# Another order of the items, one-head peeks and moved table loads in the middle of a decoder kernel

**Profile.** How to read it: one execution, slowest core, us unless ns; L and a number is a source line. 1 busy time by engine, 2 the same in 40 slices (tenths; PEclk the granted TensorE clock), 3 DMA queues, 4 the chain that set the end, 5 groups by cost and what they waited for, 6 DMA issues and landing times.

```text
span 397.7 us, 9561 instructions
## 1 busy us (share of the span) xinstructions
PE 354.4 (89%) x3232; PEld 209.3 (53%) x3232; DVE 310.6 (78%) x870; ACT 265.8 (67%) x594; POOL 163.3 (41%) x269
## 2 busy tenths in 40 slices
PE   5889999999989889987797979999889899989994
PEld 5765444454444468775286833444444444447564
DVE  5678889989998277976467676898988997479995
ACT  2426888888878757767406755887777887765751
POOL 6744653565200023445008264157677422370001
PEclk9989999999999999999998977999999999999999
DMA  6423243124330000002000220311311300000003
GB/s 217 128 61 106 71 115 81 45 61 115 86 138 2 2 0 3 0 2 65 15 2 21 61 60 23 82 42 42 80 37 49 82 2 3 2 1 2 1 2 105
DMA packets 36054, 20.00 MB, mean 50 GB/s; under 512 B 4150, under 2 KB 35046, under 8 KB 36006
## 3 DMA queue, kind: packets, MB, share of 16 engines
q1 hardware_dynamic: 34982, 17.81, 16.8%
q10 hardware_dynamic: 896, 1.31, 0.9%
q0 software_dynamic: 128, 0.26, 0.3%
HBM read 5.58 MB, written 1.05 MB: 17 GB/s over the span
## 4 chain that ended last, share of the span: by engine, by line
PE 66%; DVE 12%; ACT 6%; issue 6%; POOL 4%; DMA 3%; SPq 2%; ACTq 1%; POOLq 0%; DVEq 0%
PE pv_ps L1382 15%; PE s_ps L1336 14%; DVE negmax_sb L967 4%; PE s_ps L1439 4%; PE prep_ps L1292 3%; PE s_ps L1345 3%; PE s_ps L1675 3%; ACT probT_sb L663 3%; PE out_ps L1494 2%; PE s_ps L1462 2%; PE prep_ps L1296 2%; PE s_ps L1522 2%; PE prep_ps L1319 2%; PE out_ps L1413 2%; SPq L471 2%
## 5 line engine op out<-in xcount | busy, mean ns | idle before, releaser
L967 DVE TENSOR_REDUCE negmax_sb<-s_ps 128x2 bf16<-128x512 f32 x256 | 164.3, 690 | 35.9 <-PE s_ps L1345 35.0
L663 ACT ACTIVATE probT_sb<-s_ps 128x512 f32<-128x512 f32 x256 | 143.5, 597 | 33.7 <-PE s_ps L1336 30.8
L1336 PE MATMUL s_ps<-stack_sb 63*128 63x256 bf16 x512 | 90.7, 276 | 11.6 <-DVE negmax_sb L967 4.6
L1345 PE MATMUL s_ps<-stack_sb 62*128 62x256 bf16 x512 | 88.5, 278 | 4.7 <-DMA stack_sb<-parts_sb 2.7
L1382 PE MATMUL pv_ps<-probT_sb,v_aug_sb 128*32 128x256 f32 x1024 | 70.0, 392 | 0.5 <-ACT probT_sb L663 0.5
L1336 PEld LDWEIGHTS s_ps<-stack_sb 63*128 63x128 bf16 x512 | 31.0, 94 | 68.5 <-ACT probT_sb L663 38.0
L514 POOL TENSOR_SCALAR rstd_sb<-mv_sb 128x2 f32<-128x2 f32 x32 | 7.2, 225 | 99.5 <-DVE mv_sb L943 99.2
L1382 PEld LDWEIGHTS pv_ps<-probT_sb,v_aug_sb 128*32 128x32 f32 x1024 | 27.0, 110 | 26.1 <-issue 13.7
L1345 PEld LDWEIGHTS s_ps<-stack_sb 62*128 62x128 bf16 x512 | 30.1, 95 | 10.5 <-DVE negmax_sb L967 4.8
L686 ACT ACTIVATE qkf_sb<-prep_ps,b_qkv_sb 128x256 f32<-128x256 f32 x56 | 23.9, 472 | 13.4 <-PE prep_ps L1296 13.4
L1204 DVE SCALAR_TENSOR_TENSOR late_sb<-late_sb,level_sb,k_inv_sb 8x256 f32<-8x256 f32 x49 | 23.2, 474 | 1.8
(11 more groups left out here) (206 smaller groups left out, 640.2 us busy)
## 6 DMA issues: line engine op xcount, KB each, us to landing
stack_sb<-parts_sb SPq DMA_DIRECT2D x186, 64.0 KB, 2.1
x_all_sb<-x SPq DMA_DIRECT2D x4, 256.0 KB, 3.0
ctxT_sb<-ctxT ACTq DMA_DIRECT2D x2, 512.0 KB, 7.2
f_w_sb<-f_w SPq DMA_DIRECT2D x2, 512.0 KB, 3.7
out<-x_all_sb SPq DMA_DIRECT2D x4, 256.0 KB, 2.4
d_w_sb<-d_w SPq DMA_DIRECT2D x2, 320.0 KB, 3.7
w_att_sb<-w_att SPq DMA_DIRECT2D x2, 256.0 KB, 4.3
stack_sb<-maxrow_sb ACTq DMA_DIRECT2D x32, 4.0 KB
```

Of the source, the lines that this page charges most:

```text
L663: act.activation(probT[:, c % 8], s2_ps[c % 2][:, :, :], ACT.Exp, scale=DH ** -0.5).then_inc(exp_ready, 1)
L967: dve.tensor_reduce(negmax[:, n % 2, :, max_column(max_head(h))], first_bank(c)[:, :, :], axis=AX.X, op=ALU.max, negate=True).then_inc(max ...
L1336: i = pe.matmul(s2_ps[c % 2][:, k, :], stack[rows, s3, 1, h // 2, k * P:(k + 1) * P], stack[rows, s3, 0, h // 2, :], start=True, stop=True)
L1345: i = pe.matmul(first_bank(c)[:, k, :], stack[rows, s3, 0, hp, k * P:(k + 1) * P], stack[rows, s3, 1, hp, :], start=True, stop=True)
```

**Starting point.**

| | before |
|---|---|
| median of 3 runs, us | 396.74 (395.98 to 398.53) |
| profiled execution, us | 399.54 |
| its span, us | 397.7 |
| mean granted TensorE clock | 0.978 |
| TensorE busy | 354.4 us, 89% |
| VectorE busy | 310.6 us, 78% |
| ScalarE busy | 265.8 us, 67% |
| GpSimd busy | 163.3 us, 41% |
| chain that ended last, by engine | TensorE 66%, VectorE 12%, ScalarE 6%, issue 6%, GpSimd 4%, DMA 3% |

**Reference program.**

```python
x = x + attn16(ln(x))                 # 16 heads of 8, self attention, key scale 1/sqrt(8)
x = x + xattn1(ln(x), ctx)            # one head of 128, keys and values from ctx     (CROSS)
x = x + experts(ln(x))                # per token; changes rows 0..511 only, see below
x = x + causal1(ln(x))                # one head of 128, causal mask                   (CAUSAL)
x = x + xattn16(ln(x), ctx, ctx)      # 16 heads of 8, with output projection          (LAST)
x = x + light(x) + routed_heavy(x)    # 50 rounds of coordinate descent, top 128 of 256 rows

def experts(x):                       # w1 128x1024, w2 1024x128; the expert numbers only order the rows
    h = gelu(x_flat[token_idx] @ w1, approximate=True)
    return zeros.at[token_idx].add(w_sorted[:, None] * (h @ w2))
```

**Patch.**

- The list of the middle is reordered: CROSS 3 before CROSS 1, CAUSAL 3 before CROSS 6, and LAST 3 before CAUSAL 5. FFN_STEP becomes the step of CAUSAL 5, one place later, with both LAST 2 and LAST 3 ahead of it.
- The peeks go one head at a time: one behind each up product, and two inside each row tile's down products, at the places of PEEK_AT. From the third head on, a head waits only for the maximum that used its bank two heads before.
- At FFN_STEP ScalarE first runs a gelu on eight values that nothing reads, and the step's exps come behind the eight gelus. In the steps behind a LAST item the exps come ahead of the copies of the next projection.
- The layer-norm statistics and the normalisation of the experts' rows are done in halves, over four steps in place of two.
- The statistics of item 24 (`EXPERTS_OUT`) are taken in the step of the experts, in front of those of item 25; the norm of the first item prepared in the steady steps is taken earlier (its statistics in the last middle step, its reciprocal root before the split of LAST 4, its application at head 0).

```diff
--- before.py
+++ after.py
@@ -75,13 +75,15 @@
 SELF = (0, 2)
 
 CROSS, CAUSAL, LAST = 1, 2, 3
-MIDDLE = ((CROSS, 2), (CROSS, 0), (CROSS, 1), (CROSS, 3), (CROSS, 4), (CAUSAL, 2), (CROSS, 5), (CROSS, 6), (CAUSAL, 3), (CROSS, 7),
-          (LAST, 2), (CAUSAL, 4), (CAUSAL, 5), (LAST, 3), (CAUSAL, 6), (CAUSAL, 7), (CAUSAL, 0), (CAUSAL, 1), (LAST, 4))
+MIDDLE = ((CROSS, 2), (CROSS, 0), (CROSS, 3), (CROSS, 1), (CROSS, 4), (CAUSAL, 2), (CROSS, 5), (CAUSAL, 3), (CROSS, 6), (CROSS, 7),
+          (LAST, 2), (CAUSAL, 4), (LAST, 3), (CAUSAL, 5), (CAUSAL, 6), (CAUSAL, 7), (CAUSAL, 0), (CAUSAL, 1), (LAST, 4))
 WORK = tuple((0, b) for b in range(B)) + MIDDLE + tuple((LAST, b) for b in (5, 6, 7, 0, 1))
 MID_END = B + len(MIDDLE)
 IS_MID = tuple(l in (CROSS, CAUSAL) for l, b in WORK)
 LAST_AT = tuple(n for n in range(len(WORK)) if WORK[n][0] == LAST)
-FFN_STEP = B + 12
+FFN_STEP = B + 13
+EXPERTS_OUT = B + 16
+PEEK_AT = ((3, 7), (3, 7), (3, 7), (1, 4))
 LAST_ITEM = MID_END - 2
 
 BUSY = {(-3, 0): 10, (-3, 5): 2, (-3, 9): 4, (-1, 4): 3, (-1, 10): 3,
@@ -618,6 +620,7 @@
                         if layer(n - 3) == LAST:
                             split(pool, many(n - 3))
                     value_bias(LAST_ITEM)
+                    rstd_step_(item(B + AHEAD_C))
                     split(pool, B + 2)
                 for n in range(lo, lo + B):
                     if n == 0:
@@ -628,7 +631,7 @@
                         load_first_keys()
                         clear_stack(2)
                         rstd_step_(2)
-                    elif 3 <= n < B or n == B + AHEAD_C:
+                    elif 3 <= n < B:
                         rstd_step_(item(n))
                     add_bias(n)
                     if lo == B and n >= lo + 5:
@@ -812,12 +815,15 @@
                         if i == B:
                             u_copy(B - 1)
                         if i == FFN_STEP:
+                            act.activation(expo_f[:, :], minus_half[0:B, 0:1], ACT.Gelu_apprx_tanh)
                             f_xnT_copy()
+                        if layer(i - 1) == LAST and i != FFN_STEP:
+                            softmax_exps(i)
                         for n in ahead(i, 1):
                             qk_copy(n)
                         if i == B:
                             oT_copy(B - 1)
-                        if IS_MID[i]:
+                        if IS_MID[i] and layer(i - 1) != LAST:
                             softmax_exps(i)
                         for n in ahead(i, 1):
                             if layer(n) == CAUSAL:
@@ -831,6 +837,7 @@
                                 place_max(B, hf)
                         if i == FFN_STEP:
                             expert_gelus(0, NF)
+                            softmax_exps(FFN_STEP)
                 kv_done = 0 if lo == 0 else B
 
                 for i in steps_of(lo):
@@ -1022,21 +1029,22 @@
                                                  op0=ALU.mult, op1=ALU.add)
                 i.then_inc(x_mid, 1)
 
-            def f_norm_stats():
+            def f_norm_stats(tiles):
                 dve.wait_ge(x_mid, max(mid(place_of(CROSS, b)) for b in range(FT // NT)) + 1)
-                for k in range(FT):
+                for k in tiles:
                     dve.bn_stats(f_stats[:, k, :], x_all[:, k, :]).then_inc(f_stats_ready, 1)
-                dve.wait_ge(f_stats_ready, FT)
-                for k in range(FT):
+                dve.wait_ge(f_stats_ready, tiles[-1] + 1)
+                for k in tiles:
                     dve.bn_aggr(f_mv[:, k, :], f_stats[:, k, :]).then_inc(f_mv_ready, 1)
 
-            def f_apply():
+            def f_apply(tiles):
                 dve.wait_ge(f_rstd_ready, 2)
-                for k in range(FT):
+                for k in tiles:
                     dve.tensor_scalar(f_xn[:, k, :], x_all[:, k, :], f_mv[:, k, 0:1], f_rstd[:, k:k + 1],
                                       ALU.subtract, ALU.mult).then_inc(f_xn_ready, 1)
+
+            def f_weights():
                 dve.wait_ge(f_in, 48)
-
                 dve.tensor_tensor(f_wsum[:, :], f_ew[:, :, 0], f_ew[:, :, 1], ALU.add).then_inc(f_wsum_ready, 1)
 
             def f_residual(k):
@@ -1112,12 +1120,22 @@
                                 row_max(B, H // 2 + 2 * k)
                                 row_max(B, H // 2 + 2 * k + 1)
                                 f_residual(k)
+                        if i == FFN_STEP:
+                            ln_stats(EXPERTS_OUT)
                         for n in (ahead(i, 3) if i == B else []) + ahead(i, 4):
-                            ln_stats(n)
+                            if n != EXPERTS_OUT:
+                                ln_stats(n)
+                        if i == MID_END - 1:
+                            ln_stats(item(B + AHEAD_C))
+                        if i == FFN_STEP - 7:
+                            f_norm_stats((0, 1))
                         if i == FFN_STEP - 6:
-                            f_norm_stats()
+                            f_norm_stats((2, 3))
                         if i == FFN_STEP - 5:
-                            f_apply()
+                            f_apply((0, 1))
+                        if i == FFN_STEP - 4:
+                            f_apply((2, 3))
+                            f_weights()
 
                 for i in steps_of(lo):
                     x = prepared(i, lo)
@@ -1126,7 +1144,7 @@
                         ln = x if lo else i + 3
                         if lo == B and h == 10 and prepared(i + 1, lo):
                             ln_stats(prepared(i + 1, lo))
-                        if (lo == 0 and h == 0 or (i, h) == (B, 1)) and ln is not None and ln not in (1, 2):
+                        if lo == 0 and h == 0 and ln is not None and ln not in (1, 2):
                             ln_stats(ln)
                             if ln == 0:
                                 ln_stats(1)
@@ -1136,8 +1154,9 @@
                         if has(i + 1, lo):
                             row_max(i + 1, h)
                         if (i, h) == (B, 0):
+                            ln_apply(ln)
                             residual_one(LAST_ITEM)
-                        if h == at(lo, 2, 3) and ln is not None and ln != 1:
+                        if h == at(lo, 2, 3) and i != B and ln is not None and ln != 1:
                             ln_apply(ln)
                             if ln == 0:
                                 ln_apply(1)
@@ -1439,16 +1458,15 @@
                     pe.matmul(up_bank(c), d_w1[:, f, :], xrT[:, 2 * S * q:2 * S * (q + 1)],
                               start=True, stop=True).then_inc(d_h_psum, 1)
 
-            def peek_scores(j):
-
-                if j == 0:
+            def peek_scores(h):
+
+                if h == 0:
                     wait_stacked(pe, B)
                     pe.wait_ge(v_ready, v_count(FFN_STEP + 1))
-                else:
-                    pe.wait_ge(max_ready, H * B + 2 * j)
-                for k in range(NT):
-                    for h in (2 * j, 2 * j + 1):
-                        scores_for_max(B, h, k)
+                if h >= 2:
+                    pe.wait_ge(max_ready, H * B + h - 1)
+                for k in range(NT):
+                    scores_for_max(B, h, k)
 
             def scores_one(n):
 
@@ -1521,7 +1539,10 @@
                 for f in range(NF):
                     i = pe.matmul(expert_bank(k), f_hT[:, f, k * P:(k + 1) * P], f_w2[:, f, :],
                                   start=(f == 0), stop=(f == NF - 1))
-                i.then_inc(f_y_psum, 1)
+                    if f == NF - 1:
+                        i.then_inc(f_y_psum, 1)
+                    if f in PEEK_AT[k]:
+                        peek_scores(NF + 2 * k + PEEK_AT[k].index(f))
 
             for lo in MANY:
                 if lo == B:
@@ -1571,10 +1592,8 @@
                             expert_ready()
                             for f in range(NF):
                                 expert_up(f)
-                                if f % 2:
-                                    peek_scores(f // 2)
+                                peek_scores(f)
                             for k in range(FT):
-                                peek_scores(NF // 2 + k)
                                 expert_down(k)
                 prep_free = (qk_ready, 2 * MID_END) if lo else None
                 kv_done = 0 if lo == 0 else B
```

**Predicted.** It took TensorE to set the pace in the middle steps of single-head items, its idle time being what can be won: 2.7 + 0.9 + 1.5 + 1 + 1 - 1.5 = 5.6 us, giving 391.0 us, range 386.5 to 396.0.

**Outcome.** About level: a run takes 0.49% less time than it did.

The changed kernel takes 396.53 us (median; 392.82 to 398.66), the one before 398.18 us in the same series: a ratio of 0.9951 (0.9927 to 0.9975), about 2 us faster where 5.6 us were forecast. Executions of one kernel differ by some 4 us with the mean granted clock (for the changed one 392.8 us at 0.997, 396.9 at 0.987), and the profiled ones lie apart (399.54 us for the kernel before, 398.66 for the changed one, but 390.32 and 392.47, the shortest of theirs, for the kernels of the first and the fourth experiment), so a profiled execution is good for what happens in its stages, not for its end.

The account below looks back on a forecast made before the run.

Parts of the forecast that it names:

- peeks of one head are worth 0.9 us: Turn from up to down: one-head peeks need no pair of maxima, so some 0.9 of 1.29 us goes.
- The wait for the stacked keys: Experts' step: one more sixteen-head step ahead fills TensorE's 2.70 us wait for stacked keys; about 2.7 us can go.
- The stop and the low clock behind the experts: Behind the experts: the second item's split moves ahead of them; 1.5 us of idling and 1 us of low clock return.
- The price ahead of the experts: Ahead of the experts: the split slows VectorE, a 1.48 us wait comes a second time; experts begin about 1.5 us later.
- its case of 399 us: Experts and steps behind: stalls only move, the clock drops elsewhere, spread normalisation delays the keys; it ends at 399 us.
- The first steady step: First steady step: normalisation statistics come earlier, so the granted clock of 0.60 may rise, say 1 us gained.

Follow-up runs that it names:

- the first: The changed kernel with the peeks put back in pairs of heads at their old places, all else still changed: 392.21 us, 0.9851 of the kernel before.
- the fourth experiment: The kernel before with only the new item order, experts one step later and item 24's statistics in the experts' step: 394.34 us, ratio 0.9931.
- the kernel with doubled peeks: The changed kernel with each one-head peek's two products issued twice in a row, same result: 397.49 us in its one execution.

**Why the prediction was wrong.**

The main cause of the small gain, 2 us where 5.6 were forecast, is the one-head peeks: they hold TensorE longer than the peeks in pairs of heads. With them put back in pairs and all else changed, the kernel takes 392.21 us, 0.9851 of the time before; with them 0.9951. Added alone to the kernel before, they make it 1.0156 of its time.

- **The step that failed: that peeks of one head are worth 0.9 us, because they "need no pair of maxima" at the turn from up to down.** The wait at the turn did shrink, from 1.39 to 0.37 us, about as forecast. But the sum priced only the wait and has no term for TensorE's own time. A peek of one head holds TensorE for 0.32 us, as long as one of two heads, and each of the eight extra peeks also delays the experts' product around it. Two ups with their peeks went from 2.24 to 2.76 us and a row tile's downs alike, which is 8 x 0.52 = 4.2 us. So the stage from the first peek to the last down product went from 17.8 to 21.9 us, and the next step begins right behind it. (In this stage the second up, now behind the first peek, adds about the 1 us that the turn gave.) The term was 0.9 us of gain and should have been a loss: 4.2 us less the 1.0 of the turn by the traces, 4 us by the time of the kernel with pairs.
- **The wait for the stacked keys, 2.7 us to go by one more 16-head step ahead of the experts: right.** The wait is not in the new trace, and the first peek begins 52.3 us after the start of the middle, 52.1 before, with a step of about 3 us more ahead of it. The new order alone gave 0.9931 of the time before, 2.7 us (1.4 to 4.1); that this is the size of the term is luck, as the run holds the terms behind and ahead of the experts and waits of its own too.
- **The stop and the low clock behind the experts, 2.5 us to come back: right.** The stop of 2.02 us is gone, and the steps there run at a granted clock of 1.00 where it had been 0.83 and 0.74, in the one profiled execution of each. From the last down product to the norm of the first steady step the changed kernel needs 22.2 us where it was 27.1; without the step of about 3 us that has moved away, that is about 2 us.
- **The price ahead of the experts, 1.5 us for a second wait of 1.48 us for normalised rows: wrong.** Each kernel has one such wait ahead of the experts. Beside the second item's split VectorE normalised nothing; its next pair of normalising instructions came behind that split and took 0.60 us. What the trace has instead is a granted clock of 0.57 in the four microseconds behind the one stop, where it was 1.00 before. That made the same work 1.7 us longer (184.99 to 191.70 us, against 182.18 to 187.23 in the kernel with pairs, at 1.00). So the low clock did move ahead of the experts, as the forecast feared in its case of 399 us, but not in every execution and without undoing the gain.
- **The first steady step, 1 us from earlier statistics: not shown.** From its norm to the coordinate descent the changed kernel took 118.9 us against 121.5, with the granted clock at 0.83 where it was 0.60. But with the new order alone, which leaves the earlier statistics out, that stretch took 118.3 us with the clock at 1.00, as it did with all of the change but the one-head peeks. So the gain there goes with the clock, and no run shows that the change raised it.

The other terms make 5.6 - 0.9 = 4.7 us of gain, and the kernel that has all parts but the one-head peeks gained 1.49% of 398 us, 5.9 us (4.1 to 7.8): the rest of the sum held as a whole, though not each of its terms.

**What to carry to other kernels.**

Filling a wait with small products is priced in the engine that runs them: where two groups of small products run side by side on halves of the array, as here, splitting them loses that overlap and doubles the switches. Here that cost 0.52 us for each of eight groups, and 1.0 us of waiting was bought with it. Before splitting such a group, read from the trace how long a whole group and a half group hold the engine between its large neighbours. And where a change has several parts, the time of each alone shows what the sum hides: here one part cost 4 of the 6 us that the others brought.

**What the runs showed of the hardware.**

Two 62-row bf16 products on opposite halves of the rows run together: of a pair's four, two began at 193.01 us and the other two by 193.14 in the kernel before. On the same half they follow each other at 0.11 us, as the kernel with doubled peeks shows. In the peeks read, in five kernels, the weight load of the next up began 0.21 us after the last peek product's weights were in, whether two or four products had run. The Trainium skill, TensorEngine Tiling (Array Packing), section "Key Properties", says that a change of tiling mode drains the engine, and that different tiles can load weights and multiply in parallel. The traces agree with the second: a pair's four products last 0.33 us. The first would fit the 0.3 us that a switch into a peek and back costs beyond the products, but no run here shows a drain by itself.

A stop of 1.5 to 3.6 us was followed by a low granted clock in some executions: 0.57 behind 1.48 us in the changed kernel and 0.74 behind 3.55 us with the one-head peeks alone, but 1.00 in the changed kernel with pairs behind a stop of 1.49 us, and 1.00 in the kernel before behind 2.70 us. With the pairs' products head by head, it was 0.57 again behind 1.49 us.
